# A state space loop on TensorE: tiles of the across-chunk products rotated, exponents and powers in halves, an earlier load

### What does this kernel compute?

```python
xn = (x - mu) / jnp.sqrt(var + LN_EPS) * ln_gamma + ln_beta
dt = jnp.exp(log_dt)
dA = jnp.exp(-jnp.exp(log_A) * dt[:, None])
dB = B_param * dt[:, None]
def step(h, u):
    h = dA * h + dB * u[..., None]
    y = jnp.einsum('dn,bdn->bd', C_param, h) + D_param * u
    return (h, y)
_, ys = jax.lax.scan(step, h0, jnp.swapaxes(xn, 0, 1))
y = jnp.einsum('btd,ed->bte', y, W_out) + b_out
```

### What was edited?

In `across` the groups g and g+2 take turns, and the second writes its result to the tile one column group further, so that eight different 32x32 tiles appear in succession where there were four. `within` puts the outputs of g = 2 and 3 one column group further too, but keeps the states in place, so it splits those matmuls into 128 and 64 columns. Exponents, their exponential and GP are done in two halves, each with a semaphore count of its own. LAB is asked for three steps ahead, still into two buffers.

```diff
@@ -255,7 +255,7 @@
 
 
             def kernels(b):
-                t.wait_ge(p_gp, b + 1)
+                t.wait_ge(p_gp, 2 * b + 2)
                 if b > 0:
                     t.wait_ge(v_m, 4 * b)
                 for g in range(4):
@@ -274,28 +274,41 @@
                 t.wait_ge(s_bt, b + 1)
                 if b >= 2:
                     t.wait_ge(s_y, b - 1)
+
                 for g in range(4):
+                    o = (g // 2) * 512 + (g % 2) * 192
                     for q in range(4):
-                        ch = 4 * g + q
-                        o = (g // 2) * 512 + (g % 2) * 192
-                        chunks = bass.AP(U, b * 16 + ch, [[32768, 128], [1024, 32]])
-                        ins = t.matmul(PY[b % 2][32 * q:32 * q + 32, o:o + 192], chunks,
-                                       MB[b % 2][:, ch * 192:ch * 192 + 192], start=g % 2 == 0, stop=False,
-                                       tile_position=(0, 32 * q), skip_group_check=True)
+                        p = (q + g // 2) % 4
+                        chunks = bass.AP(U, b * 16 + 4 * g + p, [[32768, 128], [1024, 32]])
+                        m = (4 * g + q) * 192
+                        ins = t.matmul(PY[b % 2][32 * p:32 * p + 32, o:o + (192 if p == q else 128)], chunks,
+                                       MB[b % 2][:, m:m + (192 if p == q else 128)],
+                                       start=g % 2 == 0, stop=False,
+                                       tile_position=(0, 32 * p), skip_group_check=True)
+                    for q in range(4):
+                        p = (q + g // 2) % 4
+                        if p != q:
+                            chunks = bass.AP(U, b * 16 + 4 * g + p, [[32768, 128], [1024, 32]])
+                            m = (4 * g + q) * 192
+                            ins = t.matmul(PY[b % 2][32 * q:32 * q + 32, o + 128:o + 192], chunks,
+                                           MB[b % 2][:, m + 128:m + 192], start=False, stop=False,
+                                           tile_position=(0, 32 * q), skip_group_check=True)
                 ins.then_inc(t_it, 1)
 
             def across(b):
                 t.wait_ge(v_sc, b + 1)
-                for g in range(4):
+                for ge in range(2):
                     for nh in range(2):
-                        k = 2 * g + nh
-                        o = (g // 2) * 512 + (g % 2) * 192
-                        for q in range(4):
-                            r = slice(32 * q, 32 * q + 32)
-                            ins = t.matmul(PY[b % 2][r, o:o + 128],
-                                           HB[b % 2][r, 7 + k * 32:39 + k * 32],
-                                           GP[b % 4][r, k * 128:k * 128 + 128], start=False, stop=False,
-                                           tile_position=(32 * q, 32 * q), skip_group_check=True)
+                        for g in (ge, ge + 2):
+                            k = 2 * g + nh
+                            o = (g // 2) * 512 + (g % 2) * 192
+                            for q in range(4):
+                                r = slice(32 * q, 32 * q + 32)
+                                p = (q + g // 2) % 4
+                                ins = t.matmul(PY[b % 2][32 * p:32 * p + 32, o:o + 128],
+                                               HB[b % 2][r, 7 + k * 32:39 + k * 32],
+                                               GP[b % 4][r, k * 128:k * 128 + 128], start=False, stop=False,
+                                               tile_position=(32 * q, 32 * p), skip_group_check=True)
                 ins.then_inc(t_in, 1)
 
             t.wait_ge(v_gw, 1)
@@ -527,8 +540,10 @@
 
 
             def decays(b):
-                s.wait_ge(p_ar, b + 1)
-                s.activation(E2[b % 2][:, :], E2[b % 2][:, :], AF.Exp).then_inc(s_e2, 1)
+                for f in range(2):
+                    o = slice(4 * E2S * f, 4 * E2S * f + 4 * E2S)
+                    s.wait_ge(p_ar, 2 * b + f + 1)
+                    s.activation(E2[b % 2][:, o], E2[b % 2][:, o], AF.Exp).then_inc(s_e2, 1)
 
             def entries(b):
                 s.wait_ge(ld_lab[b % 2], 16 * (b // 2 + 1))
@@ -1021,10 +1036,11 @@
             def exponents(b):
                 if b >= 2:
                     g.wait_ge(t_m, b - 1)
-                    g.wait_ge(p_gp, b - 1)
-                g.tensor_tensor(bass.AP(E2[b % 2], 0, [[1056, 128], [E2S, 8], [1, E2S]]),
-                                bass.AP(LA, b * 8, [[512, 128], [1, 8], [0, E2S]]),
-                                bass.AP(IO, 0, [[E2S, 128], [0, 8], [1, E2S]]), ALU.mult).then_inc(p_ar, 1)
+                    g.wait_ge(p_gp, 2 * b - 2)
+                for f in range(2):
+                    g.tensor_tensor(bass.AP(E2[b % 2], 4 * E2S * f, [[1056, 128], [E2S, 4], [1, E2S]]),
+                                    bass.AP(LA, b * 8 + 4 * f, [[512, 128], [1, 4], [0, E2S]]),
+                                    bass.AP(IO, 0, [[E2S, 128], [0, 4], [1, E2S]]), ALU.mult).then_inc(p_ar, 1)
 
             g.wait_ge(ld_const, 16 * NCONST)
             g.wait_ge(v_la, 1)
@@ -1035,12 +1051,14 @@
             g.wait_ge(v_la, 2)
             g.wait_ge(st_lad, 16)
             for b in range(NB):
-                g.wait_ge(s_e2, b + 1)
                 if b >= 4:
                     g.wait_ge(t_in, b - 3)
-                g.tensor_tensor(bass.AP(GP[b % 4], 0, [[1024, 128], [128, 8], [1, 128]]),
-                                bass.AP(E2[b % 2], 128, [[1056, 128], [E2S, 8], [-1, 128]]),
-                                bass.AP(CB, b * 8, [[512, 128], [1, 8], [0, 128]]), ALU.mult).then_inc(p_gp, 1)
+                for f in range(2):
+                    g.wait_ge(s_e2, 2 * b + f + 1)
+                    g.tensor_tensor(bass.AP(GP[b % 4], 512 * f, [[1024, 128], [128, 4], [1, 128]]),
+                                    bass.AP(E2[b % 2], 4 * E2S * f + 128, [[1056, 128], [E2S, 4], [-1, 128]]),
+                                    bass.AP(CB, b * 8 + 4 * f, [[512, 128], [1, 4], [0, 128]]),
+                                    ALU.mult).then_inc(p_gp, 1)
                 if b + 1 < NB:
                     exponents(b + 1)
 
@@ -1155,11 +1173,11 @@
                                 ).then_inc(st_y[b % 2], 16)
 
             y.wait_ge(st_lad, 16)
-            steps(0)
-            steps(1)
+            for b in range(3):
+                steps(b)
             for b in range(NB):
-                if b + 2 < NB:
-                    steps(b + 2)
+                if b + 3 < NB:
+                    steps(b + 3)
                 if b > 0:
                     outputs(b - 1)
             o, i = weights(WOT, wot)
@@ -1309,9 +1327,15 @@
     return np.ascontiguousarray(a.reshape(NT, 128, D)[:, ::-1, :]).reshape(TOK, D)
 
 
+def _by_slots(a):
+
+    order = [4 * g + (q + g // 2) % 4 for g in range(4) for q in range(4)]
+    return a.reshape(64, 16, 64)[:, order].reshape(1024, 64)
+
+
 def _by_quads(a):
 
-    return np.ascontiguousarray(a.reshape(256, 4, 2, 32).transpose(1, 3, 0, 2).reshape(128, 512))
+    return np.ascontiguousarray(_by_slots(a).reshape(256, 4, 2, 32).transpose(1, 3, 0, 2).reshape(128, 512))
 
 
 def _expert_rows(i):
@@ -1350,7 +1374,7 @@
     base = {
         "p1a": _by_quads(i["L0_attn_log_A"]), "p1t": _by_quads(dt),
         "p1b": _by_quads(i["L0_attn_B_param"]), "p1c": _by_quads(i["L0_attn_C_param"]),
-        "p2a": i["L0_attn_log_A"].reshape(128, 512), "p2t": dt.reshape(128, 512),
+        "p2a": _by_slots(i["L0_attn_log_A"]).reshape(128, 512), "p2t": _by_slots(dt).reshape(128, 512),
         "wot": np.ascontiguousarray(i["L0_attn_W_out"].T), "gw": i["L0_ffn_gate_w"],
         "wc1": wc1, "wc2": wc2,
         "ws1": i["L0_ffn_ws1"], "ws2": i["L0_ffn_ws2"], "ws3": i["L0_ffn_ws3"],
```

### Where does the old version spend its time?

The page is one execution under the profiler, slowest core; times in us unless marked ns, Lnnn a source line. Parts: engine busy times, 40 slices in busy tenths (PEclk is TensorE's granted clock), DMA queues, the critical chain, the costliest instruction groups (busy, mean ns, idle before and its releaser), DMA issues.

```text
span 2604.8 us, 38336 instructions; the slowest of 8 cores (2583.8 to 2604.8 us)
## 1 busy us (share of the span) xinstructions
PE 2330.4 (89%) x15444; PEld 1235.4 (47%) x15444; DVE 705.5 (27%) x1161; ACT 493.9 (19%) x799; POOL 589.9 (23%) x376
## 2 busy tenths in 40 slices
PE   0058999958998899999995999999999999999999
PEld 0047888844444344444442444444444444444444
DVE  2876766633233320000000111111111111111142
ACT  6535665522111100000000111111111111111000
POOL 1056777626444003200000000000000000000120
PEclk9999999979999999999997999999999999999999
DMA  9023444366655517401064437146225326235982
GB/s 304 1 68 104 117 119 109 111 198 241 208 198 198 202 49 240 179 8 57 0 250 169 160 122 308 56 185 251 107 103 209 114 87 235 83 121 216 309 291 94
DMA packets 129375, 402.71 MB, mean 155 GB/s; under 512 B 20752, under 2 KB 61280, under 8 KB 124592
## 3 DMA queue, kind: packets, MB, share of 16 engines
q1 hardware_dynamic: 103216, 231.51, 26.8%
q0 software_dynamic: 25984, 168.74, 17.6%
HBM read 512.11 MB, written 108.27 MB: 238 GB/s over the span
## 4 chain that ended last, share of the span: by engine, by line
PE 80%; DMA 5%; issue 4%; ACT 4%; DVE 3%; POOL 2%; SPq 1%; DVEq 0%; ACTq 0%; POOLq 0%
PE ps L453 25%; PE py L438 12%; PE ps L347 8%; PE ps L385 6%; PE ps L387 6%; PE py L408 5%; PE ps L267 2%; PE py L295 2%; PE py L498 2%; PE ps L481 2%; PE ps L483 2%; PE py L282 2%; PE py L246 2%; POOL E L1025 2%; PE ps L246 2%
## 5 line engine op out<-in xcount | busy, mean ns | idle before, releaser
L267 PE MATMUL ps<-GP,E 32*128 32x128 f32 x4096 | 140.2, 282 | 140.9 <-POOL GP L1041 119.2
L453 PE MATMUL ps<-X1a,XTE 128*128 128x512 f32 x512 | 223.8, 595 | 0.2 <-ACT XTE L626 0.2
L453 PE MATMUL ps<-X1b,XTE 128*128 128x512 f32 x512 | 222.4, 592 | 0.0
L347 PE MATMUL ps<-WOT,YG 128*128 128x512 f32 x512 | 222.2, 592 | 0.0
L453 PE MATMUL ps<-X1c,XTE 128*128 128x512 f32 x480 | 208.5, 592 | 0.0
L744 DVE TENSOR_TENSOR MB<-ps,MK 128x512 f32<-128x512 f32 x256 | 177.9, 765 | 94.9 <-PE ps L267 94.7
L267 PEld LDWEIGHTS ps<-GP,E 32*128 32x128 f32 x4096 | 126.4, 191 | 155.6 <-issue 155.6
L385 PE MATMUL ps<-XT,WS 128*128 128x512 f32 x384 | 196.1, 592 | 0.0
L387 PE MATMUL ps<-XT,WS 128*128 128x512 f32 x384 | 196.1, 592 | 0.0
L1041 POOL TENSOR_TENSOR GP<-E,CB 128x1024 f32<-128x1024 f32 x64 | 146.2, 2285 | 104.3 <-ACT E L531 82.4
L1025 POOL TENSOR_TENSOR E<-LA,IO 128x1056 f32<-128x1056 f32 x64 | 133.1, 2079 | 142.9 <-DVE LA L703 127.9
(11 more groups left out here) (236 smaller groups left out, 2540.9 us busy)
## 6 DMA issues: line engine op xcount, KB each, us to landing
LAB<-lad SPq DMA_DIRECT2D x64, 512.0 KB, 4.6
xsd<-ZB SPq DMA_DIRECT2D x47, 512.0 KB, 4.9
XS<-xsd SPq DMA_DIRECT2D x47, 512.0 KB, 4.6
ysd<-YB SPq DMA_DIRECT2D x47, 512.0 KB, 2.9
U<-xo SPq DMA_DIRECT2D x16, 512.0 KB, 19.7
U<-xg SPq DMA_DIRECT2D x16, 512.0 KB, 18.0
ytd<-YST SPq DMA_DIRECT2D x256, 32.0 KB, 1.9
YG<-ytd SPq DMA_DIRECT2D x4, 2048.0 KB, 10.7
```

The lines of the kernel that those rows point to most:

```text
L267: ins = t.matmul(PS[q][:, g * 128:g * 128 + 128], past, GP[b % 4][r, k * 128:k * 128 + 128], start=nh == 0, stop=nh == 1, tile_position=(3 ...
L347: ins = t.matmul(PS[2 * (ti % 2) + h][:, :], YG[tt % 2][:, dcc * 512 + k * 128:dcc * 512 + k * 128 + 128], WOT[:, dcc * 1024 + h * 512:dcc ...
L453: ins = t.matmul(PS[2 + h][:, :], XTE[:, c * 128:(c + 1) * 128], X1[s % 3][:, o:o + 512], start=c == 0, stop=c == 7, skip_group_check=True)
```

### How long did it take before?

| | before |
|---|---|
| median of 3 runs | 2609.84 us (2606.41 to 2611.02) |
| the profiled execution, its own time | 2606.38 us |
| its span, on the slowest core | 2604.8 us (cores: 2583.8 to 2604.8) |
| busy share PE / PEld / DVE / ACT / POOL | 89 / 47 / 27 / 19 / 23 % |
| chain that ended last: TensorE's share | 80% |
| chain, lines 267 + 282 + 295 (kernels, within, across) | 2% + 2% + 2% |
| busy over all steps: matmuls L267 / L282 / L295 | 140.2 / 108.7 / 128.1 us |
| granted TensorE clock, 260 to 500 us | 1.00 |
| the loop of 64 steps | about 163 to 548 us of the span |

### What did the forecast say?

TensorE was taken to bound the loop, then masking plus kernels at the new floor: 5.45 to 5.05 us a step, 64 steps, 25 us less a few for pauses, so 23 us off 2609.8: 2587 us, range 2566 to 2612.

### Did it help?

The edit cost 1.3% of the run time.

The changed kernel takes 2642.63 us (median of 4 runs, 2639.35 to 3071.69), the kernel before 2608.12 us beside it: ratio 1.0128, 95% interval 1.0108 to 1.0148, 34 us slower.

What follows compares the result with a forecast made beforehand.

Steps and rivals of the forecast that it cites:

- Across gets faster with eight tiles: TensorE's across part of each loop step: with eight tiles busy it could fall from 1.95 to about 1.0 us.
- The way to a loss that was named as the strongest: Across: two tiles don't stream together, or 30 ns is issue pace; stays 1.95 us, about 2619 us total; slower 0.11.
- Within grows by 0.1 to 0.2 us: TensorE's within part, 1.61 us a step: 16 more narrow matmuls add perhaps 0.1 to 0.2 us.
- The masking loop takes over at 5.0 to 5.1 us: Next step's kernels wait for VectorE to empty four banks: 2.07 + 0.2 + 2.8 us is the new floor.
- The handovers before and after them: Between TensorE's kernels and VectorE's masking products: 0.2 us a step in the floor's sum.
- The pauses were booked as "a few" us: TensorE's issue pauses, some 0.5 us a step: more instructions eat a few of the 25 us gained.
- Halves and the earlier load: Halving hides GpSimd's wait for the exponential, about 4.5 us a step; earlier LAB load removes ScalarE's waits, hardly seen by TensorE.

Runs made afterwards that it cites:

- dense weights: Changed kernel with the within part's weights read as 32 neighbouring elements of U instead of 32 elements 4 KB apart (wrong inputs): 2645.45 us, ratio 1.0086.

### Why was the prediction wrong?

Forecast was a gain of 23 us (2587 us, range 2566 to 2612); measured was a loss of 34 us (2642.6 against 2608.1 us, ratio 1.0128, interval 1.0108 to 1.0148). The main cause is the 16 more matmuls a step, with their 16 more weight loads, that the split of the within part puts into TensorE's program. Taking the split out of the changed kernel, with eight tiles across, halves and early load kept, gave 0.998 of the kernel before (0.996 to 1.000); putting the split alone into the kernel before made it 0.9% slower (1.006 to 1.012). The loads and matmuls cost time in two ways, and the sum had both wrong: they lengthen VectorE's masking (2.8 to 3.3 us a step), and they make TensorE wait more often for its own code (pauses of 12 to 32 us a loop).

**Across gets faster with eight tiles: right.** It was expected at about 1.0 us instead of 1.95 us and took 1.15 us. The way to a loss that was named as the strongest, that two tiles in one row group don't stream together, did not happen; that a loss was given a chance of 0.11 was for that reason, not for the one that came.

**Within grows by 0.1 to 0.2 us: too small.** From its start to the start of across it went from 1.55 to 1.79 us (medians of 8 cores).

**The masking loop takes over at 5.0 to 5.1 us: right loop, wrong length.** This is the first step that failed. The next kernels part may start only when VectorE has emptied the banks, and the four masking products were carried over at 2.8 us from the trace before, as if nothing that the change does could slow them. They took 3.34 us. The handovers before and after them were put at 0.2 us and take 0.34 us; with the kernels part of 2.07 us that is 2.41 us at the least, in all kernels. Together it makes 5.75 us, more than TensorE's own 5.4 to 5.5 us before the change. What slows the products are the weight loads of the within part: 32 elements per partition, 4 KB apart, 48 a step instead of 32. The sign was in the old trace: the first of the four products, the one beside within, took 0.97 us, the later two, beside across, 0.68 us. With the same number of loads reading neighbouring elements, all four took 2.48 us. The page "SBUF — State Buffer" of the Trainium skill says in the section on door 1 that each access crossing to a new 16-byte line pays a penalty; the loads agree, 200 ns strided and 118 ns dense. That such loads also hold up VectorE is shown by the 3.34 against 2.48 us.

**The pauses were booked as "a few" us: the second step that failed, and it would have sunk the gain by itself.** With the dense weights the masking was shorter than the forecast had it, 2.48 us, and the kernel was as slow as ever (loop of 405.8 us, ratio 1.009, pauses of 62 us). Without the split, with eight tiles across, the masking took 2.79 us, just as forecast, and the gain was at most 0.4% (pauses 37 us, against 12 before). The forecast took pauses for a fixed sum of about 0.5 us a step, little changed by more instructions; on the core that it read, the waits called issue were only 16.4 us in 64 steps, half of that. The instruction records show what they are. In the traces of all nine kernels, each with 8 cores, the more than 2,000 pauses inside the parts of the loops all lie at one place of every 256 TensorE instructions, and 97% of them end 1.2 to 1.6 us after a packet of 16,384 bytes of the instruction queue has ended: code that came too late. The split adds 2048 instructions in 64 steps, and the page counts 8 more such packets, 133 for 125. The page "Advanced Engine Details and Errata" of the Trainium skill gives, in its section on the ISA cache, lines of 16 KB, 256 instructions each; the packets and the places of the pauses agree. Before, 256 instructions took 4.3 us or more in three quarters of the cases; now a quarter of them take 4.0 us or less, while the packet starts a median 1.5 us and one time in twenty 3.5 us or more after the last boundary, takes about 0.95 us itself, and some 1.4 us pass until TensorE goes on: 3.9 us in all, or 5.9 us. So the faster the program runs, the more often it meets its code not yet there. A step has 352 matmuls and loads instead of 320, and pauses rose from 12 to 32 us a loop. Without the split they were 37 us, against 19 us with the split and the old, slow across.

The mean time of 256 instructions stayed between 4.6 and 4.8 us in all nine kernels, whatever else was changed, so the mean step goes with the number of instructions: 5.83 to 6.05 us with 320, 6.34 to 6.43 us with 352. That the supply of code sets this pace fits all of it, but no kernel changed the number of instructions and nothing else, so as a bound it is argued and not shown.

**The clock was not in the sum.** From 170 to 530 us TensorE ran at a granted clock of 1.00 before, on all cores; after the change at 0.97 to 0.99, with dense weights at 0.93 to 0.96. After pauses the rows show stretches at the lower level, 1.2 GHz: the kernels part after one takes 3.58 us instead of 2.07. Core 5 of the changed kernel, stretches around a pause at 224 us (PEclk third from the end; from 226 to 228 us it is 0.50):

```profile
220.00:224.00 4.00, 3.11 (x117) 2.80 (x118) 3.77 (x5) 1.92 (x4) 3.78 (x3) 1.00 0.53 135
...
226.00:229.00 3.00, 3.00 (x55) 2.77 (x53) 0.20 (x1) 0.00 (x0) 0.17 (x1) 0.55 0.54 116
```

```profile
223.69 0.49 PE L267 MATMUL ps<-GP,E 32*128 32x128 f32 x5 [0.89 <-DVE MB L759]
225.05 3.58 PE L267 MATMUL ps<-GP,E 32*128 32x128 f32 x59 [0.86 <-issue]
```

**Halves and the earlier load: harmless and useless.** It was said that halving hides the wait for the exponential. It does: GpSimd's idle time ahead of GP that ended with ScalarE fell from 82.4 to 16.4 us. But TensorE had not been waiting for it: halves alone left the loop at 378 us (376 before). The LAB load asked for a step earlier brought nothing that can be seen: with the eight tiles and the split the loop took 410.5 us with it and 406.2 us without. The first explanation after the result, that GpSimd's 5.45 us a step slow VectorE down, fell as well: with the halves undone the masking took 3.38 us, and with most of the exponents' work taken from GpSimd 3.31 us.

The account, from the means of 8 cores, us in the loop: pauses +20, waits between parts +34, together +54. TensorE's time at work fell by 22 (from 359.2 to 337.3): across gave some 51 (0.80 us, 64 times), within took 15 (0.24 us, 64 times), and about 14 are left for the lower clock, which is a remainder and not measured apart. The sum is +32, and 34 were measured on the whole kernel.

Still open: how much the eight tiles would bring if code came in time. No kernel with eight tiles across had few pauses, not even those with a masking of 2.8 us or less.

### What carries over to other kernels?

A part of TensorE's program costs other engines through its weight loads, not only through its columns: before splitting a matmul in two, look at how its weights lie in memory and which engine's work runs beside it, by comparing that engine's durations beside different parts. In a kernel of many small unrolled matmuls count the instructions of a step and look at where the pauses called issue lie: if at every 256th instruction, the supply of code is the likely floor, and a part made faster may hand its gain to the pauses unless instructions go too.

### What did the runs show that was not expected?

- Weight loads of 128 x 32 float32 with elements 4 KB apart stretch a VectorE product that reads PSUM and a mask in SBUF and writes SBUF from 0.69 to 1.52 us while they run (dense weights against the changed kernel, medians of the first product); loads of 32 x 32 beside it leave it at 0.675 us.
- Two 32x32 tiles of one row group with different moving data run at once: 64 float32 matmuls of 128 columns in 1.15 us instead of 1.95 us.
- TensorE's code comes in packets of 16 KB for 256 instructions, each taking about 0.95 us beside 100 to 115 GB/s of data traffic, and where TensorE has paused for one it goes on 1.2 to 1.6 us after the packet has ended.
- GpSimd's two halves took 2 x 1441 ns for the exponents, against 2079 ns in one piece, in the changed kernel, but 2 x 1161 ns in the kernel before with halves alone. The strided weight loads stretch GpSimd's work too: with dense weights in the changed kernel one half took 1.10 us instead of 1.47 us, means of 8 cores.
